# Rebuilding the setup of a fused attention block: the rotated pair of heads last, bf16 parts by ScalarE and TensorE, query rows replicated on chip

### What is the reference?

```python
ct_q = x @ Wd_q_w + Wd_q_b                      # x: 2048 x 128, latents: 64
query = heads(ct_q @ Wu_q_w + Wu_q_b) + heads(rope(ct_q @ Wq_r_w + Wq_r_b))
ct_kv = x @ Wd_kv_w + Wd_kv_b
key = heads(ct_kv @ Wu_k_w + Wu_k_b) + heads(rope(x @ Wk_r_w + Wk_r_b))
value = heads(ct_kv @ Wu_v_w + Wu_v_b)
attn = softmax(query @ key.T / sqrt(144)) @ value
h = layernorm(x + attn @ Wo_w + Wo_b)
out = layernorm(h + quantise(h) @ quantise(weight).T + bias)
```

### What was edited?

- The pairs are worked in the order 1 to 7, then 0: the rotated pair comes last. Pairs 1 and 2 are the first two units, replicated on chip; five pairs of keys go through DRAM instead of six. All query rows are replicated on chip, and `q_parts` is gone.
- `x` is loaded by two transfers on ScalarE's queue (one of 512 columns, one of 1536) instead of four on SyncE's; the 448 KB of bias rows are not loaded, and a 64 KB pair of identities is.
- Biases come from TensorE products in place of a VectorE product and reduction. Key weights are one tile, folded by one product.
- The bf16 parts are taken from PSUM: an engine writes the high part as bf16, TensorE subtracts it in PSUM with a negated identity, and the next part is read. ScalarE does so for the first pairs, VectorE for the queries. For the stored pairs GpSimd takes two of the three parts.
- 28 pieces of side work are placed in steps 0 to 46, three of them ahead of step 0. The rotated pair is split by GpSimd after unit 0.
- The quantisation of the last weight leaves steps 34 to 46 and stands behind step 63. The bias of the attention's output is added to `x` behind unit 6 of GpSimd instead of unit 1.
- There are 7 warming products instead of 12, five others as fillers in the setup, and none in steps 10 and 11.

```diff
-WARM_UP = 12
-FILL_FROM, FILL_UNTIL, FILLERS = 10, 12, 2
...
+V_BIAS = 52
...
+WARM_UP = 7
+FOLD_FILL, X_FILL = 3, 2
...
-W_QUANT = 34
...
+SIDE = (("quick", (0, 0), 0), ("quick", (0, 1), 1), ("main", 0, 7),
+        ("rest", 0, 7), ("quick", (0, 2), 0), ("quick", (0, 3), 1), ("main", 1, 7), ("main", 2, 6), ("rest", 1, 7),
+        ("main", 3, 0), ("rest", 2, 6), ("rest", 3, 0),
+        ("quick", (1, 0), 1), ("quick", (1, 1), 7), ("quick", (1, 2), 6), ("quick", (1, 3), 0),
+        ("value", 0, 1), ("value", 1, 7), ("query", 1, 6),
+        ("value", 2, 7), ("value", 3, 7), ("query", 2, 7), ("query", 3, 7), ("turned_query", 0, 7),
+        ("turned", 0, 7), ("turned", 1, 7), ("turned", 2, 7), ("turned", 3, 7))
+BEFORE = 3
+GROUPS = {0: (3, 4), 1: (4, 6), 2: (6, 8), 3: (8, 10), 4: (10, 12), 5: (12, 16), 7: (16, 17), 8: (17, 18), 9: (18, 19),
+          12: (19, 20), 14: (20, 21), 20: (21, 22), 28: (22, 23), 30: (23, 24), 36: (24, 25), 38: (25, 26),
+          44: (26, 27), 46: (27, 28)}
+BEFORE_E = 19
...
-                def load_x(c):
-                    cols = slice(c * CH, (c + 1) * CH)
-                    sp.dma_start(x_sb[:, cols], xT[:, cols]).then_inc(x_loaded[c], 16)
                 sp.dma_start(w_fold_sb[:], w_fold).then_inc(w_fold_loaded, 16)
-                load_x(0)
-                sp.dma_start(w_bias_sb[:], w_bias).then_inc(w_bias_loaded, 16)
                 sp.dma_start(w_in_sb[:], w_in).then_inc(w_in_loaded, 16)
-                for c in range(1, NC):
-                    load_x(c)
+                sp.dma_start(idents_sb[:], idents).then_inc(idents_loaded, 16)
                 for i in range(2):
                     sp.dma_start(tab_sb[:, i, :], tables[:, i, :]).then_inc(tab_loaded[i], 16)
-                sp.dma_start(rep_sb[:], sel_rep).then_inc(rep_loaded, 16)
+                sp.dma_start(sel_sb[:], sel).then_inc(sel_loaded, 16)
+                sp.dma_start(late_sb[:], w_late).then_inc(late_loaded, 16)
+                for g in range(2):
+                    sp.dma_start(KS[g * HALF:g * HALF + NPART, QUICK:QUICK + STORED, :],
+                                 ones_rows.unsqueeze(1).to_broadcast([NPART, STORED, S])).then_inc(ones_loaded, 16)
...
-                def load_q(half):
-                    for first_term, terms in RUNS:
-                        src = by_row(q_parts, half)[(NPART - terms) * HD:].rearrange("p r s -> p (r s)")
-                        dst = QS[term_rows(half, first_term, terms), COMPACT:NP, :]
-                        sp.dma_start(dst.rearrange("p r s -> p (r s)"), src).then_inc(q_loaded, 16)
...
+                def less(b, rows, part, cols):
+                    return pe.matmul(ps[0:rows, b, 0:cols], negident[0:rows, 0:rows], part, start=False, stop=True,
+                                     skip_group_check=True)
+                def key_part(b, unit, parts, c, part):
+                    return pe.matmul(ps[0:REP, b, :], sel_sb[quad(c), 0, unit % 2, part, :], parts[quad(c), part, :],
                                      start=part == 0, stop=part == NPART - 1)
-                def side_work(n):
-                    kind, job, b = SIDE[n]
+                def query_parts(b, col, block, odd, parts):
+                    for part in range(NPART):
+                        mm = pe.matmul(ps[0:REP, b, col:col + SQ], sel_sb[quad(block), 1, odd, part, :],
+                                       parts[quad(block), part, 0:SQ], start=part == 0, stop=part == NPART - 1)
+                    return mm
...
+                def side_group(first, last):
+                    kind = SIDE[first][0]
+                    for n in range(first, last):
+                        side_wait(n)
+                    if kind in ("quick", "turned"):
+                        parts = quick_bf if kind == "quick" else turned_bf
+                        if kind == "turned":
+                            pe.wait_ge(turned_split, 4)
                         for part in range(NPART):
-                            mm = replicate(b, second_bf, job, part)
-                    mm.then_inc(side_full, 1)
-                def zero_product(b):
-                    pe.matmul(bank(b), warm[:], warm[:].unsqueeze(1).to_broadcast([P, CH // P, P]), start=True, stop=True)
+                            for n in range(first, last):
+                                what, b = SIDE[n][1:]
+                                unit, c = what if kind == "quick" else (TURNING, what)
+                                mm = key_part(b, unit % QUICK if kind == "quick" else 0, parts, c, part)
+                                if part == NPART - 1:
+                                    mm.then_inc(side_full, 1)
+                        return
+                    for n in range(first, last):
+                        kind, what, b = SIDE[n]
+                        if kind == "main":
+                            mm = pe.matmul(ps[0:MAIN, b, :], w_keys[:, W_K:W_K + MAIN], x_sb[:, chunk(what)], start=True,
+                                           stop=True)
+                        elif kind == "rest":
+                            pe.wait_ge(side_read, side_index("main", what) + 1)
+                            mm = less(b, MAIN, main_bf[0:MAIN, 0, chunk(what)], CH)
+                        elif kind == "value":
+                            pe.wait_ge(value_w, 1)
+                            for t in range(CH // P):
+                                kb = what * (CH // P) + t
+                                mm = pe.matmul(bank(b)[:, t * P:(t + 1) * P], x_sb[:, kb * P:(kb + 1) * P], w_value[:],
+                                               start=True, stop=True)
+                        elif kind == "query":
+                            for u in query_units(what):
+                                mm = query_parts(b, (u % 2) * SQ, u // 2, u % 2, q_bf)
+                        else:
+                            pe.wait_ge(turned_split, 4)
+                            mm = query_parts(b, 0, 0, 1, turned_bf)
+                        mm.then_inc(side_full, 1)
...
+                fold(KEYS_BANK, F_DOWN, F_A, KEY_COLS).then_inc(folded, 1)
+                fold(QUERY_BANK, F_DQ2, F_Q, P).then_inc(folded, 1)
+                quad_dots(BIAS_A, F_A)
+                quad_dots(BIAS_LATENT, F_LATENT)
+                quad_dots(BIAS_ROT, F_ROT)
+                quad_dots(BIAS_TURNED, F_TURN)
+                dots(BIAS_K, F_K, 0)
+                dots(BIAS_Q, F_Q, 1).then_inc(dots_full, 1)
+                fold(VALUE_BANK, F_DOWN, F_V, P).then_inc(folded, 1)
+                for _ in range(FOLD_FILL):
+                    zero_product(MISC)
                 pe.wait_ge(x_loaded[0], 16)
                 pe.wait_ge(query_w, 1)
-                main_product("q")
-                pe.wait_ge(key_w, 1)
-                pe.wait_ge(pair_w, 3)
-                main_product(0)
-                for c in range(1, NC):
-                    pe.wait_ge(x_loaded[c], 16)
-                compact(0).then_inc(rot_full, 1)
-                compact(1).then_inc(rot_full, 1)
+                pe.matmul(bank(Q_BANK)[:, 0:SQ], w_query[:], x_sb[:, 0:SQ], start=True, stop=True).then_inc(q_full, 1)
+                for _ in range(X_FILL):
+                    zero_product(MISC)
+                pe.wait_ge(idents_loaded, 16)
+                pe.wait_ge(q_part, 1)
+                less(Q_BANK, P, q_bf[:, 0, :], SQ).then_inc(q_full, 1)
+                pe.wait_ge(x_loaded[1], 16)
+                pe.wait_ge(keys_w, 1)
+                compact(QUICK_BANK, W_A).then_inc(quick_full, 1)
+                pe.wait_ge(q_part, 2)
+                less(Q_BANK, P, q_bf[:, 1, :], SQ).then_inc(q_full, 1)
+                pe.wait_ge(bias_set, 1)
+                compact(ROT_BANK, W_ROT).then_inc(rot_full, 1)
+                pe.wait_ge(quick_part, 1)
+                less(QUICK_BANK, P, quick_bf[:, 0, :], CH).then_inc(quick_full, 1)
                 pe.wait_ge(value_w, 1)
-                compact(2).then_inc(rot_full, 1)
-                pe.wait_ge(proj_read, 1)
-                compact(3).then_inc(proj_full, 1)
-                main_product(1)
-                main_product(2)
-                main_product(3)
-                pe.wait_ge(rep_loaded, 16)
-                pe.wait_ge(rot_step, 4)
-                pe.wait_ge(proj_read, job_done("second"))
-                for part in range(NPART):
-                    pe.wait_ge(first_split, part + 1)
-                    for job in REP_JOBS:
-                        mm = replicate(REP_BANK[job], first_bf, job, part)
-                        if part == NPART - 1:
-                            mm.then_inc(rep_full, 1)
+                compact(TURN_BANK, W_TURNED).then_inc(rot_full, 1)
+                pe.wait_ge(quick_part, 2)
+                less(QUICK_BANK, P, quick_bf[:, 1, :], CH).then_inc(quick_full, 1)
+                pe.wait_ge(sel_loaded, 16)
+                pe.wait_ge(q_part, 3)
+                query_parts(Q_BANK, 0, 0, 0, q_bf)
```

(131 more changed lines are left out.)

459 lines of the change are left out of this document (182 added, 277 removed).

### Where does the old version spend its time?

The page is one execution under the profiler, slowest core; times in us unless marked ns, Lnnn a source line. Parts: engine busy times, 40 slices in busy tenths (PEclk is TensorE's granted clock), DMA queues, the critical chain, the costliest instruction groups (busy, mean ns, idle before and its releaser), DMA issues.

```text
span 147.9 us, 2943 instructions; the slowest of 8 cores (142.4 to 147.9 us)
## 1 busy us (share of the span) xinstructions
PE 124.2 (84%) x1116; PEld 44.5 (30%) x1116; DVE 109.5 (74%) x192; ACT 95.2 (64%) x189; POOL 27.7 (19%) x59
## 2 busy tenths in 40 slices
PE   7966996999799897299989989989989879899040
PEld 2431242736323221122222222222222413263030
DVE  0070698999999899067989999989989253269953
ACT  4016096774589987178898898898898897810010
POOL 8104169841002000400200200200200410101000
PEclk9975899999999999659999999999999999999755
DMA  4999303266779773000000000000000000000001
GB/s 115 215 212 355 94 7 80 58 168 105 172 138 168 103 85 64 2 0 0 4 0 0 4 0 0 4 0 0 4 4 0 0 4 0 4 0 0 2 0 35
DMA packets 4744, 8.17 MB, mean 55 GB/s; under 512 B 694, under 2 KB 3030, under 8 KB 4538
## 3 DMA queue, kind: packets, MB, share of 16 engines
q1 hardware_dynamic: 4730, 7.98, 24.9%
HBM read 6.52 MB, written 1.46 MB: 54 GB/s over the span
## 4 chain that ended last, share of the span: by engine, by line
PE 42%; DVE 21%; issue 14%; ACT 10%; DMA 6%; POOL 2%; SPq 2%; DVEq 0%; POOLq 0%; ACTq 0%
PE ps L491 11%; PE ps L478 10%; ACT probs L652 7%; DVE pmax L759 7%; PE ps L440 7%; DMA x_sb<-xT 6%; PE ps L371 3%; PE ps L388 3%; PE ps L359 2%; ACT QS L645 2%; DVE first_bf L748 2%; PE ps L512 1%; DVE nt L862 1%; SPq L284 1%; PE ps L397 1%
## 5 line engine op out<-in xcount | busy, mean ns | idle before, releaser
L759 DVE TENSOR_REDUCE pmax<-ps 128x2 f32<-128x1024 f32 x64 | 77.4, 1223 | 10.0 <-PE ps L440 9.1
L652 ACT ACTIVATE probs<-ps 128x512 f32<-128x512 f32 x128 | 68.9, 598 | 9.9 <-PE ps L478 9.5
L478 PE MATMUL ps<-QS,KS 51*128 51x256 bf16 x256 | 44.9, 280 | 3.2 <-ACT probs L652 3.1
L440 PE MATMUL ps<-KS,QS 51*128 51x512 bf16 x128 | 44.4, 397 | 0.2 <-ACT KS L616 0.2
L491 PE MATMUL ps<-probs,VS 128*9 128x256 f32 x512 | 40.5, 388 | 1.2 <-ACT outT L657 0.8
L478 PEld LDWEIGHTS ps<-QS,KS 51*128 51x128 bf16 x256 | 13.8, 95 | 41.6 <-ACT probs L652 14.7
L944 POOL TENSOR_TENSOR mparts<-negm,zeros 128x4 bf16<-128x4 f32 x8 | 1.7, 214 | 63.3 <-DVE negm L766 63.3
L397 PE MATMUL ps<-warm 128*128 128x512 bf16 x41 | 12.0, 448 | 1.3 <-DVE warm L681 1.0
L491 PEld LDWEIGHTS ps<-probs,VS 128*9 128x9 f32 x512 | 7.8, 88 | 15.8 <-issue 12.5
L440 PEld LDWEIGHTS ps<-KS,QS 51*128 51x128 bf16 x128 | 11.0, 94 | 3.5 <-DVE pmax L759 1.6
L645 ACT COPY QS<-ps 3x256 bf16<-3x256 bf16 x16 | 5.8, 363 | 5.2 <-PE ps L502 4.9
(11 more groups left out here) (116 smaller groups left out, 102.4 us busy)
## 6 DMA issues: line engine op xcount, KB each, us to landing
k_parts<-main_bf SPq DMA_DIRECT2D x8, 144.0 KB, 2.3
x_sb<-xT SPq DMA_DIRECT2D x4, 256.0 KB, 9.4
KS<-k_parts SPq DMA_DIRECT2D x4, 192.0 KB
KS<-k_parts SPq DMA_DIRECT2D x2, 288.0 KB
tab_sb<-tables SPq DMA_DIRECT2D x2, 256.0 KB, 9.0
rep_sb<-sel_rep SPq DMA_DIRECT2D x1, 480.0 KB, 8.5
w_bias_sb<-w_bias SPq DMA_DIRECT2D x1, 448.0 KB, 6.2
KS<-k_parts SPq DMA_DIRECT2D x4, 96.0 KB
```

Of the source, the lines that this page charges most:

```text
L440: return pe.matmul(bank(R0 + 2 * (t % 2) + g), QS[rows, unit, qt * P:(qt + 1) * P], KS[rows, unit, kc * CH:(kc + 1) * CH], start=True, sto ...
L478: mm = pe.matmul(bank(b)[:, half * SQ:(half + 1) * SQ], KS[rows, unit, kb * P:(kb + 1) * P], QS[rows, unit, :], start=True, stop=True)
L652: act.activation(probs[:, j % PROBS, g, :], bank(exp_bank(j) + g), ACT.Exp, scale=INV_TEMP).then_inc(e_used, 1)
L759: dve.tensor_reduce(pmax[:, unit % 2, 2 * qt:2 * qt + 2, kc], ps[:, b:b + 2, :], AX.X, ALU.max).then_inc(r_used, 1)
```

### How fast was the old version?

| | us |
|---|---|
| median of 3 runs (lowest, highest) | 148.35 (147.25, 148.78) |
| the profiled execution's own time | 149.72 |
| its span, slowest core (core 7) | 147.9 |
| spans of the seven other cores | 142.4 to 143.2 |
| PE busy, share of the span | 124.2 (84%) |
| DVE busy | 109.5 (74%) |
| ACT busy | 95.2 (64%) |
| POOL busy | 27.7 (19%) |
| DMA moved | 8.17 MB |

### What did the forecast say?

Setup and steps were taken to decide, with all three engines close to full in the steps. 148.35 - 8 (setup) - 4.5 (stall) + 2.5 (side work net) was given as 137.85, raised to 139 us for clock and bank waits; range 134.5 to 144.5.

### Did it help?

The edit cost 3.7% of the run time.

The changed kernel is slower: 153.71 us (median), against 148.56 us for the kernel before beside it, a ratio of 1.037 (95% interval 1.030 to 1.044). The profiled execution took 153.62 us, with spans of 149.2 to 151.8 us. The forecast was 139 us.

A forecast was written before the change was run, and what follows sets the result against it.

The forecast's parts named there:

- the side work: Steps 12 to 46: nine added pieces, each a ScalarE read of about 0.6 us and up to 1.1 us of TensorE, cost about 5.5 us.
- the setup: Before step 0: x lands an estimated 2 us earlier and rotation and split leave the path; first maximum at 18 us, 8 us earlier.
- the price of moved work: Steps 12 to 46: about 5.5 us added by nine pieces, about 3 us of quantisation removed, net loss 2.5 us.
- The relief by the moved quantisation: Steps 12 to 46: weight quantisation leaves VectorE, about 3 us gained, and hides behind the last exponentials.
- three ScalarE reads: Setup path before step 0: ScalarE reads the quick pairs three times, a subtraction between them, replacing the rotation and its split.
- a lower clock in the setup and for waits in the first steps: Setup with fewer fillers, and bank waits in the first steps: something lost, taking the sum from 137.85 to 139 us.
- The stall of one core: Slowest core: GpSimd waited 12.8 us for xres, VectorE up to 4.5 us behind it; moving the addition gains about 4.5 us.
- The way to a slower kernel that the prediction named: Step 16 waits for stored keys' DRAM round trip, the clock falls; with side work 151 us; slower by over 1% given 0.07.

### Why the prediction of 139 us was wrong: the side work was under-priced and the setup over-credited

**Main cause of the measured outcome.** The change put nine pieces of side work (values, query rows, keys of the rotated pair) and the products of the value bias into steps 12 to 52, where TensorE has no room. With all of them left out (values and rows of other units used in their place) the kernel took 144.95 us instead of 153.6, so they cost 8.7 us. That is more than the whole slowdown of 5.2 us against the kernel before. With TensorE's products alone put back it took 152.28 us, with ScalarE's reads alone 146.99 us: the products are worth 7.3 us, the reads 2.0 alone and 1.3 on top of the products.

**The step that turned the forecast gain into a loss is the price of moved work.** The prediction charged 5.5 us for the nine pieces and credited 3 us for the quantisation of the weight leaving the same steps, a net loss of 2.5 us. The runs give 8.7 less 0.4, or 8.3 us. The prediction saw that all three engines were near full, but 5.5 us is about what the nine ScalarE reads of 0.6 us come to. The products with those of the value bias add up to about 7.4 us by their rows in the kernel after, and the prediction did not ask which engine had slack. A step without side work is 0.21 + 0.11 + 0.26 + 0.11 + 0.55 us of TensorE's products end to end, 1.24 us, as long as the maximum on VectorE (1.23 us). Eight steps (one unit, one pair of heads) took 10.6 us, since at each change of unit ScalarE copies the rows of the maximum (0.75 us) and TensorE waits for it (0.46 us). In the unit with two key pieces of the rotated pair, a piece whose products hold TensorE for 0.78 us lengthened the unit by 0.78 us, and a read of 0.69 us on ScalarE by 0.14 us; over all units the reads cost 2.0 us of their 5.7. Taking the reads one step later, so that ScalarE need not wait for the piece, changed nothing (153.59 us). By the Trainium skill, "TensorE: Matmul & The Clock Gate", section "Back-to-back issue gap", an isolated 512-column product takes about 216 ns at full clock, and one in a sustained stream about 131 ns; estimates by these are 0.65 and 0.39 us for a piece of three. The three fillers of 512 columns at full clock agree with the first: 0.65 us from their start to the next product (6.53 to 7.18 us, the run with `x` behind the folded weights). The unit grew by 0.78 us for each piece, and the measurement decides.

**The relief by the moved quantisation was put at 3 us and was 0.4 us.** Before, the two units that held the quantisation of the weight took 10.73 and 10.96 us on all eight cores; with the quantisation moved and no late pieces the same two took 10.63 us each. No run moves the quantisation alone, so this is a comparison of units. The 13 short operations, about 3 us in all, had sat mostly in VectorE's gaps. VectorE's busy share of 93% was taken for a limit, but TensorE's chain was the limit.

**The setup was to start the maxima 8 us earlier, at 18 us; on the slowest core they started at 23.6, 2.3 us earlier.** This is the largest miss of a single term, 5.7 us. The prediction had the path go through three ScalarE reads. The trace has it go through TensorE alone, behind the folded weights. The first reason is the transfer order. With `x` issued from ScalarE at the same moment as the folded weights from SyncE, the weights (361 KB) landed at 9.0 us on that core, against 4.4 us for the 312 KB before, and the folds start the chain. With `x` put behind them on SyncE's queue they landed at 4.5 us and the kernel took 150.94 us, 2.7 us less. By the Trainium skill, "DMA: Bandwidth & Descriptors", section "Issuing engines are not separate DMA queues", transfers issued by different engines run on the same 16 DMA engines and interleave. By that rule the trace agrees: `x` itself landed at 11.7 us and at 11.6 us in the two orders, and only what it was mixed with came later. The second reason is work and clock: behind the weights the chain holds 14.6 us of TensorE's folds, bias products, fillers (2.1 us of them), projections and subtractions, of which the prediction named only the subtractions. The first 6.6 us of it ran at the lower clock, after TensorE had been idle for 4.85 us. The same products took 3.6 us where the granted clock was 1.00, so 3.0 of the 14.6 us are the clock's. The prediction had allowed about 1 us for a lower clock in the setup and for waits in the first steps together. What keeps the clock up here was not tried.

**The stall of one core was found rightly, and over-sized.** In the kernel before, one core stood waiting for the rows of `x` behind unit 1, and the prediction gave 4.5 us for no longer doing so. With this edit alone on the kernel before, the time fell from 148.36 to 146.05 us, 2.3 us. The 4.5 us were read from one execution of 149.72 us and taken off a median of 148.35, and the slowest of the cores is at 144.3 us without the stall. In that one execution the stall was even longer than its 4.5 us: the unit took 15.82 us against 10.63. The granted clock read 0.55 from 60 to 64 us and 0.60 from 64 to 68, after TensorE had waited 3.80 us for the split of the maximum.

**The first steps were dismissed with about 1 us.** The first eight steps grew from 9.7 to 11.4 us with fourteen early pieces in them; no run takes these out. The next eight grew by 3.5 us on the slowest core, of which 1.4 us is TensorE's clock: in the same execution they took 13.64 us there and 12.20 us on the one core whose clock stayed at 1.00. The kernel before, with fillers in steps 10 and 11, kept 1.00 from 34 to 46 us on all eight cores. That the missing fillers are the reason was not tried.

**The sum itself had a slip.** 148.35 - 8 - 4.5 + 2.5 is 138.35 and not 137.85 us. It changes nothing in the outcome.

**The ledger.** 148.4 us before, less 2.3 for the stall, is 146.05 (measured). The rebuilt setup and first steps without the late pieces give 144.95, another 1.1 less: the maxima start about 3 us earlier, and the first 16 steps give back nearly as much (1.7 us and, at the lower clock, 1.2 us); the quantisation and what was left of the stall make up the rest. The late pieces add 8.7, which makes 153.6.

**The way to a slower kernel that the prediction named was not the one taken.** It named the keys' round trip through DRAM stalling step 16, with side work as a companion. The eight steps from step 16 took 10.63 us once the pieces were out, so no such stall is in them. What it named as the companion was enough by itself.

### What carries over to other kernels?

Before work is moved into a tight loop, add up the step's chain on each engine by the durations of its instructions. Here the engine whose sum equalled the step made the kernel longer by nearly all that was moved into it (TensorE, 7.3 us of 7.4). The 5.7 us moved into ScalarE cost 2.0 us, and taking about 3 us away from VectorE gained 0.4. A second queue brought no bandwidth here (`x` landed at 11.7 and 11.6 us): issue what starts the chain ahead of large transfers, on whichever queue they are. A stall seen in one execution is worth what it is worth in the median, so size it there, or by an experiment of one line.

### What did the runs show that had not been expected?

The moment of landing varies by core with two queues in play: the 361 KB of folded weights took 6.1 us from issue on core 0 and 8.2 us on core 7 of the same execution, and the first maximum came at 21.6 and 23.6 us. With `x` behind them on the same queue they took 2.9 to 3.8 us on the eight cores.

Whether the clock falls in a stretch is not settled by the program alone: in one execution of the kernel whose ScalarE reads come one step later, with the same instructions on all cores, two cores kept 1.00 from 38 to 46 us and took 12.04 us for unit 1 (steps 8 to 15), and six fell to between 0.54 and 0.76 from 38 to 42 us and took 13.1 to 14.6 us.
